# A chunk's chain of maxima begun one step earlier, and half of the last weighings moved to VectorE

## What was changed

The chain's transpose on TensorE moves from step 5 of a chunk to step 4, and each of VectorE's parts of the chain one pair of steps earlier. Behind the loop, of the steps from 847 on, those with an odd number are weighed by VectorE (`weigh`: one product over all four heads, one copy of the weights), with semaphores of their own, and the one-hot matrix of pass 44's step 16, which GpSimd began and ScalarE finished, is made by VectorE in one operation.

```diff
+        def shared(n):
+            return isinstance(n, int) and n >= NCH * T - LAG + 3 and n % 2 == 1
+
+        def shared_till(n):
+            return sum(shared(k) for k in range(NCH * T - LAG, n + 1))
...
-                    if j == 14 and lagged(c, 16):
+                    if j == 14 and lagged(c, 16) and main(c):
                         offsets(2 * c - 2, 0)
...
-                    if j == 16 and lagged(c, 16):
+                    if j == 16 and lagged(c, 16) and main(c):
                         onehot(c, 0)
...
+                        if shared(n):
+                            continue
                         need(act, s_ape, n - 3)
...
                     if closed(c):
-                        if j == 5:
+                        if j == 4:
                             pe.wait_ge(s_red, c * HT)
...
-                        if j % HT == 6:
+                        if j % HT == 6 and main(c):
                             pe.wait_ge(*((s_oh, c - 1) if j < HT else (s_ohs, c)))
-                        pe.wait_ge(s_w, n + 1)
+                        elif j % HT == 6:
+                            pe.wait_ge(s_oh, c - 1 if c == NCH and j < HT else c)
+                        if shared(n):
+                            pe.wait_ge(s_wv, shared_till(n))
+                        elif isinstance(n, int):
+                            pe.wait_ge(s_w, n + 1 - shared_till(n))
+                        else:
+                            pe.wait_ge(s_w, n + 1)
...
+            def weigh(n):
+                c, j = divmod(n + LAG, T)
+                p = c % 2
+                x, slot, k = (p if j < 16 else 1 - p), (p * T + j + 4) % RV, (j + 4) % T
+                if j >= 16:
+                    dve.wait_ge(s_ex, c)
+                dve.wait_ge(s_ape, n - 3)
+                dve.wait_ge(s_vj, n // 2 + 1)
+                at = w[:, j % 4, :].rearrange("p (h k) -> p h k", h=H)
+                nc.vector.tensor_tensor(at[:, :, 0:C], vj[:, slot, :].rearrange("p (h k) -> p h k", h=H),
+                                        ex[:, x, :, k].unsqueeze(2).to_broadcast([P, H, C]), ALU.mult).then_inc(s_wo, 1)
+                nc.vector.tensor_copy(at[:, :, C], ex[:, x, :, k]).then_inc(s_wo, 1)
+                dve.wait_ge(s_wo, 2 * shared_till(n))
+                dve.sem_inc(s_wv, 1)
...
-                    if q == 3 and closed(c):
+                    if q == 2 and closed(c):
                         step(2)
...
+                    if not main(c) and q == 7 and lagged(c, 16):
+                        onehot(2 * c - 2, 0)
...
-                    if q == 5 and closed(c):
+                    if q == 4 and closed(c):
                         step(11)
...
-                    if q == 3 and closed(c):
+                    if q == 2 and closed(c):
                         step(4)
...
-                    if q == 5 and closed(c):
+                    if q == 4 and closed(c):
                         step(12)
...
-                    if q == 3 and closed(c):
+                    if q == 2 and closed(c):
                         step(6)
...
+                    if not main(c) and shared(c * T + j + 3 - LAG) and lagged(c, j + 3):
+                        weigh(c * T + j + 3 - LAG)
                     if lagged(c, j + 1):
                         add(c, j + 1, here[1])
...
-                    if q == 4 and closed(c):
+                    if q == 3 and closed(c):
                         step(8)
...
-                    if q == 4 and closed(c):
+                    if q == 3 and closed(c):
                         step(10)
...
                     if closed(c):
-                        if q == 2:
+                        if q == 1:
                             dve.wait_ge(s_mt, c)
```

More of the change, by code:

```diff
@@ L867, in edges @@
         s_oh, s_w, s_ape, s_acc, s_init = (st.sem(n) for n in ("s_oh", "s_w", "s_ape", "s_acc", "s_init"))
-        s_resc, s_vinit, s_off, s_abs, s_ohs = (st.sem(n) for n in ("s_resc", "s_vinit", "s_off", "s_abs", "s_ohs"))
+        s_resc, s_vinit, s_off, s_abs, s_ohs, s_wv, s_wo = (st.sem(n) for n in ("s_resc", "s_vinit", "s_off", "s_abs", "s_ohs", "s_wv", "s_wo"))
         s_mt, s_m, s_D, s_et, s_ex, s_Y = (st.sem(n) for n in ("s_mt", "s_m", "s_D", "s_et", "s_ex", "s_Y"))
```

## The computation

```python
q = (x @ Wq + bq).reshape(n, H, C)
k = (x @ Wk + bk).reshape(n, H, C)
v = (x @ Wv + bv).reshape(n, H, C)
e = (edge_attr @ We).reshape(-1, H, C)
kj = k[src] + e
vj = v[src] + e
logits = jnp.einsum('ehc,ehc->eh', q[dst], kj) / np.sqrt(C)
m = jax.lax.stop_gradient(jax.ops.segment_max(logits, dst, num_segments=n))
ex = jnp.exp(logits - m[dst])
denom = jax.ops.segment_sum(ex, dst, num_segments=n)
a = ex / (denom[dst] + 1e-16)
agg = jax.ops.segment_sum(vj * a[:, :, None], dst, num_segments=n)
return agg.reshape(n, H * C) + x @ Ws + bs
```

## Baseline

| what | before |
|---|---|
| time, median of 3 runs | 4569.61 us (4563.62 to 4580.13) |
| time of the profiled execution | 4569.16 us, span 4567.2 us |
| TensorE (PE) busy | 4193.2 us, 92% |
| VectorE (DVE) busy | 3701.8 us, 81% |
| ScalarE (ACT) busy | 2952.7 us, 65% |
| GpSimd (POOL) busy | 2776.1 us, 61% |
| mean granted clock of TensorE | 0.964 |
| L1005 and L1007, weighing by ScalarE | 1856.5 and 342.2 us |
| L1080, additions to acc by VectorE | 731.1 us |

### Profiler output for the unedited kernel

How to read it: one execution, slowest core, us unless ns; L and a number is a source line. 1 busy time by engine, 2 the same in 40 slices (tenths; PEclk the granted TensorE clock), 3 DMA queues, 4 the chain that set the end, 5 groups by cost and what they waited for, 6 DMA issues and landing times. The chain is left out here.

```text
span 4567.2 us, 104277 instructions
## 1 busy us (share of the span) xinstructions
PE 4193.2 (92%) x19602; PEld 3428.0 (75%) x19603; DVE 3701.8 (81%) x8323; ACT 2952.7 (65%) x10407; POOL 2776.1 (61%) x2804
## 2 busy tenths in 40 slices
PE   7989999999999999979899999999999999559994
PEld 4557888788788788846678887888887888359993
DVE  6549999999899999945499998999999999644443
ACT  2217788788778788841178887887877888534231
POOL 1027777777777777600277776777777776234465
PEclk9989999999999999989999999999999999679997
DMA  4548777777777777635577777777777776342343
GB/s 133 161 151 229 219 220 221 206 218 220 205 216 219 211 216 219 200 103 166 175 231 220 217 221 206 220 219 212 218 217 211 216 220 203 133 135 96 96 140 122
DMA packets 577383, 874.82 MB, mean 192 GB/s; under 512 B 110389, under 2 KB 442229, under 8 KB 576598
## 3 DMA queue, kind: packets, MB, share of 16 engines
q0 software_dynamic: 150656, 488.11, 35.8%
q1 hardware_dynamic: 383536, 331.31, 25.0%
q10 hardware_dynamic: 42534, 48.33, 3.3%
HBM read 782.54 MB, written 84.87 MB: 190 GB/s over the span
## 5 line engine op out<-in xcount | busy, mean ns | idle before, releaser
L958 POOL DMA_INDIRECT edge_kv<-kvD,edge_ix x1760 | 1748.9, 994 | 807.9 <-issue 523.7
L1005 ACT ACTIVATE edge_w<-edge_vj,edge_ex 128x64 f32<-128x64 f32 x7040 | 1856.5, 335 | 425.1 <-PE edge_pa L1046 286.7
L1023 PE MATMUL edge_ps<-edge_We,edge_ea 112*128 112x256 f32 x7040 | 1842.6, 384 | 50.9 <-DMA edge_ea<-ea_t_dram 19.8
L1023 PEld LDWEIGHTS edge_ps<-edge_We,edge_ea 112*128 112x128 f32 x7040 | 1323.0, 191 | 297.4 <-issue 60.6
L1046 PE MATMUL edge_pa<-edge_w,edge_oh 128*128 128x260 f32 x3520 | 1101.7, 395 | 80.1 <-DVE acc L1080 40.5
L1027 PE MATMUL edge_ps<-acc,edge_oht 128*128 x3520 | 1057.8, 381 | 0.4 <-issue 0.4
L1046 PEld LDWEIGHTS edge_pa<-edge_w,edge_oh 128*128 128x128 f32 x3520 | 624.6, 190 | 279.7 <-issue 113.2
L1080 DVE TENSOR_TENSOR acc<-acc,edge_pa 128x260 f32 x1760 | 731.1, 415 | 112.0 <-PE edge_pa L1046 57.4
L1027 PEld LDWEIGHTS edge_ps<-acc,edge_oht 128*128 128x128 f32 x3520 | 675.0, 192 | 95.8 <-issue 1.1
L1126 DVE TENSOR_TENSOR edge_kj<-edge_kv,edge_ps 128x512 f32<-128x512 f32 x880 | 599.2, 681 | 113.5 <-PE edge_ps L1027 64.6
L1158 DVE TENSOR_TENSOR edge_prod<-edge_kj,edge_ps 128x512 f32<-128x512 f32 x880 | 598.2, 680 | 0.0
(11 more groups left out here) (265 smaller groups left out, 3794.5 us busy)
## 6 DMA issues: line engine op xcount, KB each, us to landing
edge_ea<-ea_t_dram SPq DMA_DIRECT2D x1760, 112.0 KB
edge_kb<-relD SPq DMA_DIRECT2D x178, 160.0 KB
edge_kv<-kvD,edge_ix POOLq DMA_INDIRECT x1760
ffn_xr<-xsD SPq DMA_DIRECT2D x112, 128.0 KB
ysD<-ffn_yo SPq DMA_DIRECT2D x112, 128.0 KB
kvD<-open_kvs ACTq DMA_DIRECT2D x49, 256.0 KB
kvD<-mid_kvs ACTq DMA_DIRECT2D x49, 256.0 KB, 2.7
edge_pen<-penD SPq DMA_DIRECT2D x352, 32.0 KB
```

The lines of the kernel that those rows point to most:

```text
L958: nc.gpsimd.indirect_dma_start(out=kv[:, j % HT, :], out_offset=None, in_=g.kvD, in_offset=bass.IndirectOffsetOnAxis(ap=ix[:, h, j % HT:j ...
L1005: nc.scalar.activation(w[:, j % 4, h * CA:h * CA + C], vj[:, slot, h * C:(h + 1) * C], ACT.Copy, scale=ex[:, x, h, k:k + 1])
L1023: nc.tensor.matmul(ps[:, j % 4, 0:D], ea[:, j % HT, k, :], We[:, k, :], start=(k == 0), stop=(k == 1))
```

## Measured

The kernel now needs 6.8% more time.

The changed kernel takes 4881.55 us (median of 8 runs, 4876.71 to 4889.95) against 4571.17 us before: 1.068 times as long (95% interval 1.067 to 1.070), 310 us more. The forecast of 4559 us, with a range of 4540 to 4578, lay far off.

The account below looks back on a forecast made before the run. The prediction took TensorE, with VectorE close behind, to set the pace in the loops and ScalarE to be the limit behind them. It summed 4570 - 7 (loops) - 4 (behind them) = about 4559 us, range 4540 to 4578.

Parts of the forecast that it names:

- VectorE does the same work as before, only packed closer: In the loops: unchanged VectorE work, closer behind the chunk's one-hot, returns half the gain as waits for acc, leaving -7 us.
- TensorE's wait for Df: In the loops: 7.3 us of waiting in the first layer's loop vanishes with the earlier chain, about 14.6 us for two layers.
- The way to the slower side: In the loops: bunched VectorE work delays TensorE 0.3 us in each of 86 chunks, +26 us, about 4596 us; slower: chance 0.15.
- the limit behind the loops passes from ScalarE to VectorE: Behind the loop: about 13 weighings move, relieving ScalarE of 13 us and a one-hot; VectorE reaches 27.0 of 30 us.
- 2 us a layer: Behind the loops: the expected gain from sharing the weighings, -4 us in all.
- a moved weighing: Behind the loop: costs VectorE 0.72 us: product 0.38, weights' copy about 0.13, waits for its own results 0.21; 13 make 9.4 us.

## Review

### Why the prediction was wrong

- **That VectorE does the same work as before, only packed closer, was the step that failed.** The prediction let half of the 14.6 us that the earlier chain was to gain come back as waits. VectorE does the same instructions in the loops, but one of them became twelve times as long. The main cause of the 310 us: one pair of steps earlier, the chain's scan for X (128x20), a VectorE instruction with both inputs in SBUF, falls into the one-hot that GpSimd makes (128x1280), which reads SBUF too, and stands still until GpSimd's one-hot and the copy after it are done, 3.03 us instead of 0.26 in 76 of 88 chunks. The one-column step dl, later in the chain, meets another GpSimd copy in the same way (0.58 us on average instead of 0.23). That is 226 us of VectorE's time, and TensorE, which waits for VectorE's additions, stands idle in front of its summing matmul for 325 us instead of 80. Its granted clock in the loops also fell, from 0.99 to 0.98 and 0.97, and its matmuls there took 77 us more. With the three small tiles that these steps read (TT, GX and a mask) in PSUM, the order unchanged, the scan took 0.25 us beside the same one-hot, and the kernel took 4631 us, 61 us over the kernel before instead of 310. In the prediction's sum there was no term for GpSimd at all. The trace before held the sign: 255 ns in the median for X, and 3149 at most.
- **That TensorE's wait for Df, the end of the chain, goes was right.** It was 7.3 us in the first loop and is gone. The 14.6 us for both layers were drowned in the loss.
- **The way to the slower side that the prediction named, VectorE's work bunched at the head of the chunk, was not the main loss.** It was put at 0.3 us a chunk and 26 us. With the three tiles in PSUM the loops are still 24 and 34 us longer than before, 58 us, of which about 4 us are one more scan of the chain that met a one-hot in two chunks. Whether bunching is the cause of the rest, or the tiles' place in PSUM, is not shown.
- **That the limit behind the loops passes from ScalarE to VectorE and 2 us a layer are gained was wrong.** Every second weighing went from ScalarE to VectorE there. The stretches grew by 5 us each, and with the chain put back and only this part of the change left, the kernel was 16 us slower than before (4576 against 4560 us). ScalarE was relieved as forecast, from 29.0 to 12.9 us of 30. VectorE's share was mis-sized: a moved weighing was put at 0.72 us of its time, waits for its own results of 0.21 us included, but the 0.24 us of waiting in front of the product and the 0.35 us in front of the next addition were left out. In the steady part a pair of steps takes 2.16 us with the work shared, and took 2.1 us when ScalarE did both weighings. Taking turns, VectorE, TensorE and ScalarE wait for each other, and none of them is full. The loss itself falls earlier: the exponentials of the last chain begin 15.3 us behind the first loop instead of 11.1, for TensorE, held at summing matmuls that wait for VectorE's additions, comes to the chain's matmul 4.5 us after its input Df is ready instead of 0.8.

### What to carry to other kernels

Before moving a VectorE instruction, look at whether it reads two tensors from SBUF and what GpSimd does at the new time; a tile of a few columns that is read beside GpSimd's work may be put into PSUM instead. In a profile such a standstill is no wait: it hides in the duration, so compare min, median and max of an instruction of fixed size, and lay the long ones over the other engines' timelines. When work is handed from a full engine to another one, count the waits of the hand-over per step, not only the busy time.

### What the runs showed of the hardware that was not expected

- In the changed kernel the scan that stood still did not get its turn between two GpSimd instructions. GpSimd's one-hot ran from 1000.73 to 1003.07 us and its copy from 1003.00 to 1004.06; the scan, begun at 1001.06, ended at 1004.12. Its 3.06 us are the rest of the one-hot and the whole copy, and so it was in all 76 chunks. The Trainium skill, "SBUF — State Buffer", section "SBUF: two separate sides", calls the shared pair of ports an exclusive lock that goes to whichever instruction starts first; here the scan had started before the copy, and the copy still went ahead.
- The order is not always that one. With the chain at its old place and GpSimd's one-hot begun two steps later, the scan did get its turn in 82 of the 84 chunks in which it stood still. There a one-hot ran from 1013.61 to 1015.94 us and the copy from 1015.88 to 1016.93; the scan, begun at 1014.95, ended at 1015.99. The next scan, for Y, begun at 1015.92, then stood still until 1016.99, past the copy. What decides which of them goes first was not found.
- A narrow instruction stands still as well: dl, one column wide, took 0.20 us at least and 1.09 us at most in the changed kernel, and 1.54 us at most once the scan's second input lay in PSUM.
